# Gated cross-attention and mixture feed-forward: logits ahead of the output product, its bank changed, the reciprocal widened between two quads' exponentials

**Profile.** One profiled execution on the slowest core, in us unless ns is written; L12 is line 12 of the kernel. 1 busy time (PEld: TensorE's weight loads), 2 busy tenths in 40 slices (PEclk: granted clock), 3 DMA queues, 4 the chain that ended last, 5 costly groups with the idle time before them and its releaser, 6 DMA issues.

```text
span 754.0 us, 22434 instructions
## 1 busy us (share of the span) xinstructions
PE 712.4 (94%) x5988; PEld 433.6 (58%) x5988; DVE 609.1 (81%) x1546; ACT 545.2 (72%) x1930; POOL 586.5 (78%) x873
## 2 busy tenths in 40 slices
PE   6898999999999999999759899999999999999997
PEld 4566777776777777776524344444444444444443
DVE  7999999999999999999749677667776766777653
ACT  5797999999999999999614455565555556555553
POOL 3667978788987878878716788888888888888886
PEclk9899999999999999999859899999999999999999
DMA  9421222222222222222058598888899888889983
GB/s 353 138 67 47 68 63 65 63 64 59 68 61 69 57 70 57 70 61 62 8 128 199 128 214 204 194 204 199 205 224 219 196 194 204 200 198 228 217 199 94
DMA packets 69680, 102.17 MB, mean 136 GB/s; under 512 B 16896, under 2 KB 52096, under 8 KB 69120
## 3 DMA queue, kind: packets, MB, share of 16 engines
q1 hardware_dynamic: 68624, 96.99, 52.8%
q10 hardware_dynamic: 1008, 4.59, 1.5%
HBM read 96.31 MB, written 5.24 MB: 135 GB/s over the span
## 4 chain that ended last, share of the span: by engine, by line
PE 66%; DVE 15%; ACT 8%; issue 6%; DMA 2%; POOL 1%; DVEq 1%; ACTq 0%; POOLq 0%; SPq 0%
PE ps L524 7%; PE ps L525 7%; PE ps L526 7%; PE ps L540 7%; PE ps L541 7%; PE ps L542 7%; ACT soft L625 4%; PE ps L440 4%; PE ps L363 3%; DVE negmax L885 2%; PE ps L418 2%; PE ps L397 2%; PE ps L375 2%; DVE sums L865 2%; PE ps L455 2%
## 5 line engine op out<-in xcount | busy, mean ns | idle before, releaser
L1172 POOL TENSOR_TENSOR hid_lo<-hid,hid_hi 128x512 f16<-128x512 f32 x256 | 293.3, 1160 | 78.6 <-ACT hid_hi L699 69.5
L699 ACT CAST hid_hi<-hid 128x512 f16<-128x512 f32 x256 | 157.0, 618 | 164.4 <-DVE hid L1017 164.2
L1017 DVE SCALAR_TENSOR_TENSOR hid<-ps,gates_wide 128x512 f32<-128x512 f32 x256 | 176.1, 689 | 110.9 <-PE ps L526 75.2
L625 ACT ACTIVATE soft<-ps,negmax 128x77 f32<-128x77 f32 x512 | 158.4, 337 | 10.5 <-DVE negmax L885 9.2
L1122 POOL TENSOR_TENSOR wmain<-soft,prob_g 128x512 f32<-128x512 f32 x64 | 76.1, 1189 | 57.1 <-ACT soft L625 53.8
L625 ACT ACTIVATION_READ_ACCUMULATOR soft<-ps,negmax 128x1 f32 x512 | 111.1, 217 | 0.0
L524 PE MATMUL ps<-x_hi,keys_hi 128*128 128x512 f16 x256 | 98.9, 386 | 0.0
L525 PE MATMUL ps<-x_lo,keys_hi 128*128 128x512 f16 x256 | 98.9, 386 | 0.0
L526 PE MATMUL ps<-x_hi,keys_lo 128*128 128x512 f16 x256 | 98.8, 386 | 0.0
L540 PE MATMUL ps<-hid_hi,values_hi 128*128 128x512 f16 x256 | 97.8, 382 | 0.7 <-ACT hid_hi L699 0.5
L541 PE MATMUL ps<-hid_hi,values_lo 128*128 128x512 f16 x256 | 97.7, 382 | 0.0
(11 more groups left out here) (156 smaller groups left out, 1533.8 us busy)
## 6 DMA issues: line engine op xcount, KB each, us to landing
gates_wide<-gates_dram SPq DMA_DIRECT2D x256, 256.0 KB, 7.5
mask_in<-in_mask SPq DMA_DIRECT2D x64, 128.0 KB, 2.1
ctxT<-in_ctx SPq DMA_DIRECT2D x64, 102.5 KB, 2.0
probT<-in_fsideT SPq DMA_DIRECT2D x64, 64.0 KB, 1.9
out<-keys_raw SPq DMA_DIRECT2D x16, 256.0 KB, 8.0
prob_g<-in_fside SPq DMA_DIRECT2D x64, 38.5 KB, 1.8
x_all<-in_x SPq DMA_DIRECT2D x1, 1280.0 KB, 16.1
keys_raw<-in_keys ACTq DMA_DIRECT2D x1, 1024.0 KB, 10.7
```

What stands on the lines that cost most here:

```text
L625: v = act.activation(soft[:, p, h * KEYS:(h + 1) * KEYS], ps[:, bank_lg[r], (h - 4 * r) * KEYS:(h - 4 * r + 1) * KEYS], ACT.Exp, bias=negm ...
L699: act.copy(hid_hi[:, f % RING, :], hid[:, f % LAG, :]).then_inc(hhi_ready, 1)
L1017: dve.scalar_tensor_tensor(hid[:, f % LAG, :], ps[:, bank_u[f % UP], :], 0.0, gates_wide[:, f, :], ALU.max, ALU.mult).then_inc(hid_ready, 1)
L1172: pool.tensor_tensor(hid_lo[:, f % RING, :], hid[:, f % LAG, :], hid_hi[:, f % RING, :], ALU.subtract).then_inc(hlo_ready, 1)
```

**Starting point.**

- time, median of 3 runs (lowest to highest): 752.99 us (752.58 to 753.5)
- the profiled execution: its own time, its span: 755.77 us, 754.0 us
- busy in the whole span: TensorE, VectorE, ScalarE, GpSimd: 712.4, 609.1, 545.2, 586.5 us
- busy in the stretch 300 to 330 us (attention loop): the same: 29.55, 29.01, 29.49, 23.86 us
- busy in the stretch 450 to 600 us (feed-forward): the same: 150.00, 104.40, 85.59, 124.39 us
- last logits of attention, first feed-forward product: about 352 us, 382 us

**Reference program.**

```python
def attention(query, ctx, prob, mask):
    q, k, v = heads(query @ wq + bq), heads(ctx @ wk + bk), heads(ctx @ wv + bv)
    logits = einsum("bhqd,bhkd->bhqk", q, k) / sqrt(8) + (1 - mask) * -1e9
    attn = softmax(logits, axis=-1) * prob[:, None]
    return merge(einsum("bhqk,bhkd->bhqd", attn, v)) @ wo + bo

def experts(x):
    gates = sigmoid(x @ expert_sel.T)
    gate_full = gates where it is among the top 4 of its row, else 0
    scores = relu(einsum("nd,edf->nef", x, keys)) * gate_full[:, :, None]
    return einsum("nef,efv->nv", scores, values)

x = x + tanh(g_xattn) * attention(layernorm(x), ctx, prob, mask)
x = x + tanh(g_ffn) * experts(layernorm(x))
```

**Change tried.** TensorE issues a sequence's logits ahead of the output product of the sequence three steps older; that product is written to the bank of the transposed weights (`bank_p`) instead of the values' bank, and the waits for that bank's readers move with it. ScalarE widens the reciprocal of the row sums (`rexp`) after the first quad's exponentials instead of ahead of them. VectorE takes the first two row maxima directly behind the row sums, and the reciprocal and the residual after them. The second layer norm's statistics are taken in the attention steps for the first 25 sequences alone, and for the other 39 in the second halves of the first two feed-forward groups; what follows from them (variance, root, offsets) moves from the first group to the third, and covers the sequences from 24 on instead of 20.

```diff
--- before.py
+++ after.py
@@ -49,9 +49,9 @@
 X_CUTS = [0, 4, 8, 16, 28, 44, 64]
 FILL = 3
 MID = 7
-FIRST = 20
+FIRST = 24
 SHARE = 5
-NORM_CUTS = [0, 4, 8, 16, 44, 84, 128]
+NORM_CUTS = [0, 4, 8, 16, 44, 88, 128]
 STRIP = 4 * DH
 CTX_COLS = KREM + KMAIN + P
 KWIDE = KEYS + KREM
@@ -389,7 +389,6 @@
                         pe.wait_ge(attn_w, 16)
                     after(pe, vremm_ready, u)
                     after(pe, oT_ready, u - 1)
-                    after(pe, x1_ready, u - 1)
                     pe.matmul(ps[:, bank_v, HALF * STRIP:HALF * STRIP + P], ctxT[:, slot, KREM + KMAIN:KREM + KMAIN + P], wv_sb[:],
                               start=True, stop=True)
                     for e in range(2):
@@ -414,6 +413,7 @@
 
                     pe.wait_ge(w_ready, u + 1)
                     after(pe, p_copied, u)
+                    after(pe, x1_ready, u - 1)
                     for c in range(4):
                         last = pe.transpose(ps[:, bank_p, c * P:(c + 1) * P],
                                             wmain[:, c, :], ident[:])
@@ -428,7 +428,6 @@
                     pe.wait_ge(vrem_ready, u + 1)
                     after(pe, vremm_ready, u + 1)
                     after(pe, oT_ready, u)
-                    after(pe, x1_ready, u)
                     o = HALF * STRIP + P
                     for turn_of in range(3):
                         for r in range(QUADS):
@@ -448,13 +447,13 @@
                         pe.wait_ge(magn_ready, 3)
                         pe.matmul(ps[:, bank_d, 3 * P:3 * P + 3], ones[:], magn[:], start=True, stop=True).then_inc(magn_shared, 1)
                     project_qk(t + 1, q, (slot + 1) % RING4, used4(1))
+                if batch(t):
+                    logits()
                 if batch(t - 3):
                     pe.wait_ge(oT_ready, t - 2)
                     pe.wait_ge(gated_w, 3)
-                    after(pe, vremm_ready, min(t - 1, B) if isinstance(t, int) else t - 1)
-                    pe.matmul(ps[:, bank_v, HALF * STRIP + P:HALF * STRIP + 2 * P], oT[:], wo_g[:], start=True, stop=True).then_inc(r_done, 1)
-                if batch(t):
-                    logits()
+                    after(pe, p_copied, min(t - 1, B) if isinstance(t, int) else t - 1)
+                    pe.matmul(ps[:, bank_p, 0:P], oT[:], wo_g[:], start=True, stop=True).then_inc(r_done, 1)
                 if batch(t - 1):
                     turn_d(t - 1, q)
                     project_v(t - 1, (slot - 1) % RING4)
@@ -516,6 +515,8 @@
                     pe.wait_ge(p_copied, B)
                     pe.wait_ge(d_copied, B)
                     pe.wait_ge(keys_split, 2 * (BLOCKS - 2))
+                if isinstance(i, int) and i == 0 and f == 2:
+                    pe.wait_ge(x1_ready, B)
                 if isinstance(i, int) and i == 0 and f == BLOCKS - 2:
                     pe.wait_ge(keys_split, 2 * BLOCKS)
                 after(pe, hid_ready, n - UP + 1)
@@ -654,14 +655,15 @@
                     after(act, qk_done, min(t + 1, B) if isinstance(t, int) else t + 1)
                     cols = slice(0 if batch(t + 2) else P, 2 * P if batch(t - 2) else P)
                     act.copy(ct[:, p, cols], ps[:, bank_c, 2 * P + cols.start:2 * P + cols.stop]).then_inc(ct_copied, 1)
+                if batch(t):
+                    after(act, rsum_ready, t - 1)
+                    after(act, w_ready, t - 1)
+                    exponentials(0)
                 if batch(t - 1):
                     act.wait_ge(rsum_ready, t)
                     after(act, ct_done, t + 3)
                     act.copy(rexp[:], rsum[:, q, :, None].broadcast_to([P, H, DH])).then_inc(rexp_ready, 1)
                 if batch(t):
-                    after(act, rsum_ready, t - 1)
-                    after(act, w_ready, t - 1)
-                    exponentials(0)
                     exponentials(1).then_inc(exp_done[0], 1)
                     act.wait_ge(shifted, t + 1)
                     o = soft[:, p, HALF * KEYS:H * KEYS]
@@ -717,8 +719,6 @@
                             copy_g(i + 1)
                     if group(i + 2):
                         if f == 11:
-                            if isinstance(i, int) and i == FIRST // TILES - 3:
-                                act.wait_ge(norm_ready[5], 1)
                             normed(i + 2)
 
             def extra(t):
@@ -747,6 +747,7 @@
             act.wait_ge(x1_ready, B)
             for i in range(3):
                 body(i, i % 2)
+            act.wait_ge(norm_ready[5], 1)
             with act.Fori(1, GROUPS // 2 - 2) as k:
                 body(k * 2 + 1, 1)
                 body(k * 2 + 2, 0)
@@ -863,28 +864,28 @@
                 if batch(t - 1):
                     dve.wait_ge(exp_done[1], t)
                     dve.tensor_reduce(sums[:, q, HALF:H], heads_of(soft[:, q, HALF * KEYS:H * KEYS]), AX.X, ALU.add).then_inc(sumb_ready, 1)
-                    dve.wait_ge(sumb_ready, t)
-                    dve.wait_ge(exp_done[0], t)
-                    after(dve, rexp_ready, t - 2)
-                    dve.reciprocal(rsum[:, q, :], sums[:, q, :]).then_inc(rsum_ready, 1)
-                if batch(t - 4):
-                    token_stats2(t - 4)
                 if isinstance(t, int) and t == SHARE:
                     dve.wait_ge(magn_shared, 1)
                     dve.wait_ge(q_ready, t + 2)
                     dve.tensor_scalar(magn_all[:], ps[:, bank_d, 3 * P:3 * P + 3], 1.0, None, ALU.mult).then_inc(magn_read, 1)
-                if batch(t - 3):
-                    b = bass.ds(t - 3, 1)
-                    dve.wait_ge(r_done, t - 2)
-                    dve.wait_ge(xb_ready, t - 2)
-                    dve.tensor_tensor(x_all[:, b, :].rearrange("p o d -> p (o d)"), ps[:, bank_v, HALF * STRIP + P:HALF * STRIP + 2 * P], xb[:, q, :],
-                                      ALU.add).then_inc(x1_ready, 1)
                 if batch(t):
                     for r in range(2):
                         dve.wait_ge(lg_done[r], t + 1)
                         dve.tensor_reduce(negmax[:, p, 4 * r:4 * r + 4],
                                           heads_of(ps[:, bank_lg[r], 0:4 * KEYS]),
                                           AX.X, ALU.max, negate=True).then_inc(max_ready[r], 1)
+                if batch(t - 1):
+                    dve.wait_ge(sumb_ready, t)
+                    dve.wait_ge(exp_done[0], t)
+                    after(dve, rexp_ready, t - 2)
+                    dve.reciprocal(rsum[:, q, :], sums[:, q, :]).then_inc(rsum_ready, 1)
+                if batch(t - 3):
+                    b = bass.ds(t - 3, 1)
+                    dve.wait_ge(r_done, t - 2)
+                    dve.wait_ge(xb_ready, t - 2)
+                    dve.tensor_tensor(x_all[:, b, :].rearrange("p o d -> p (o d)"), ps[:, bank_p, 0:P], xb[:, q, :],
+                                      ALU.add).then_inc(x1_ready, 1)
+                if batch(t):
                     for r in range(2, 4):
                         dve.wait_ge(lg_done[r], t + 1)
                         dve.tensor_reduce(negmax[:, p, 4 * r:4 * r + 4],
@@ -1028,17 +1029,22 @@
                     hidden(i, f)
                     if f == 10 and group(i - 1):
                         residual(i - 1, 1 - p, uses)
-                    if isinstance(i, int) and i == 0 and f == 9:
-                        dve.wait_ge(bn2_ready, B)
-                        variance(5)
-                    if isinstance(i, int) and i == 0 and f == 11:
-                        root_guess(5)
-                        root_better(5, 0)
-                    if isinstance(i, int) and i == 0 and f == 12:
-                        root_better(5, 1)
-                    if isinstance(i, int) and i == 0 and f == 13:
-                        root_better(5, 2)
-                        offsets(5, 13)
+                    if isinstance(i, int) and i < 2 and f >= BLOCKS // 2:
+                        first = FIRST + 1 + i * BLOCKS + (2 + i) * (f - BLOCKS // 2)
+                        for u in range(first, min(first + 2 + i, B)):
+                            token_stats2(u)
+                    if isinstance(i, int) and i == 2:
+                        if f == 8:
+                            dve.wait_ge(bn2_ready, B)
+                            variance(5)
+                        if f == 11:
+                            root_guess(5)
+                            root_better(5, 0)
+                        if f == 12:
+                            root_better(5, 1)
+                        if f == 13:
+                            root_better(5, 2)
+                            offsets(5, 13)
                     if group(i + 1):
                         if f == 0:
                             low_x(i + 1, 1 - p)
@@ -1072,6 +1078,8 @@
                     dve.wait_ge(late_in, 16)
                     magnitude(1, values_raw[:])
                     magnitude(2, selT)
+                if 3 <= t < FILL * UNROLL:
```

(12 more changed lines are left out.)

**Predicted.** The prediction took three full engines and their mutual waits to set the attention loop's pace, with ScalarE the bound after the change. Gains of 4.7, 0.7 and 0.5 us, together about 6 us, gave 747.3 us, range 742.5 to 752.

**Effect.** Change in run time: -1.6%.

The changed kernel takes 741.87 us (median of 4 runs, 739.47 to 742.04) against 752.79 us: a ratio of 0.9842, 95% interval 0.9821 to 0.9863.

What follows compares the result with a forecast made beforehand.

Steps and rivals of the forecast that it cites:

- the early steps: Attention steps before the 36 last, where VectorE keeps its statistics: a gain of 0.7 us in all.
- ScalarE as the new bound: Attention loop: ScalarE's work only changes its order, so it becomes the bound at about 5.18 us a step.
- The late 36 steps: The 36 last attention steps: a gain of 0.13 us each, 4.7 us together.
- The drained end: End of the attention part, where the statistics lie in the chain: a gain of 0.5 us.
- The way to the other side: Attention loop: reciprocal delays second quad, product awaits weights' copy; 0.1 us in each of 60 steps, 759 us; slower 0.13.
- the moved statistics cost nothing in the feed-forward part: Feed-forward part: 39 statistics move there, VectorE idles a third of the time, TensorE sets the pace; nothing charged.

**Why the prediction was wrong.**

The direction was right and the size was not: 5.7 us were forecast (747.3 from 752.99; the terms add up to 5.9), 10.9 came (741.87 from 752.79), and 741.87 lies under the range of 742.5 to 752. The step that failed is the one that took VectorE's load for the bound wherever VectorE keeps its statistics, and so gave the early steps only 0.7 us. What set the pace there was a ring of waits, and opening it shortened these steps as much as the late ones.

**The main cause of the gain.** The step was a ring: attention output on VectorE, output product on TensorE, logits behind it, first row maximum on VectorE, the rest of VectorE's step, attention output: 1.84 us to the first maximum and 3.45 us on, the 5.29 us of the step, and the product started 0.05 us after the attention output had ended. Putting the logits in front of the product, the product into another bank and the residual behind the first maxima opens it. Done alone in the old kernel, these bring the ordinary step from 5.29 to 5.15 us and the time to 746.08 us (ratio 0.9906, interval 0.9874 to 0.9938), 6.6 us of the 10.9. How much each of the three gives no run tells; in the changed kernel with the old bank the logits' place alone made 0.26 us a step (5.86 against 5.60 us). Moving the statistics alone left the ordinary step at 5.29 us: VectorE then waited 0.18 us for the logits.

**ScalarE as the new bound, at about 5.18 us: the size came out, the mechanism only in part.** The step measured 5.15 us, and the profile counts no idle time on ScalarE. The prediction's sum was 1.85 us of copies, 0.26 for the widened reciprocal and 3.07 from the first exponential on; the step from 309.77 to 314.93 us has 1.85, 0.19 and 3.12, so that two errors offset each other in part. And ScalarE is not alone: its wide exponential starts 0.03 us after VectorE's shift of the logits ends, in every step of the late loop, as it did before. In the changed kernel waits on three engines link up, from one copy of the queries (L647) to the one two steps later:

```profile
310.85 0.44 ACT L647 ACTIVATE qT<-ps,bias_qs 128x128 f32<-128x128 f32 x1
...
311.44 0.63 PE L409 MATMUL ps<-w,soft 128*128 128x128 f32 x4
...
315.03 0.80 PE L363 MATMUL ps<-kblk,qT 32*128 32x308 f32 x8
...
316.12 0.86 DVE L874 TENSOR_REDUCE negmax<-ps 128x4 f32<-128x308 f32 x2 [0.19 <-PE ps L375]
...
318.56 0.85 DVE L905 TENSOR_TENSOR soft<-ps,negmax 128x308 f32<-128x308 f32 x2
...
319.45 0.80 ACT L670 ACTIVATE soft<-soft 128x616 f32<-128x616 f32 x1
...
321.15 0.44 ACT L647 ACTIVATE qT<-ps,bias_qs 128x128 f32<-128x128 f32 x1
```

TensorE's transposes (L409) write the bank that this copy reads. The copy ends at 311.29, their weights load 0.11 us later, in every step of the late loop, and they start at 311.44. The logits (L363) follow, VectorE's first maxima wait 0.19 us for them, the shift (L905) ends at 319.41, the wide exponential (L670) starts at 319.45, and the copy comes again 10.30 us after the first one: two steps of 5.15. This new ring is read from the trace; no run opens it, so whether ScalarE alone would allow a shorter step is not shown.

**The late 36 steps, 4.7 us: right.** From the 29th wide exponential to the 64th, 35 steps, the traces have 5.1 us.

**The early steps, 0.7 us: the term that failed.** I took VectorE for the bound wherever it keeps its statistics, and so gave these steps almost nothing. They gained 5.2 us in the traces, start included: from step 14 to 28 every step is 5.15 us, though 25 of the 64 statistics are still taken up to step 27. These 15 steps make 2.7 us of it (79.9 us before, 77.3 after); the other 2.5 us lie in the start and the steps up to 13, and no run separates them. VectorE was busy nearly all the time (29.01 of 30 us before), but it was not what the step waited for; a full engine inside a ring looks the same as a full engine that sets the pace. The proof is the old kernel with logits first alone, which keeps all 64 statistics in the steps and has ordinary steps of 5.18 us in the early loop and 5.13 to 5.15 in the late one.

**The drained end, 0.5 us: too small, by how much is open.** From the last wide exponential to the first feed-forward product the traces have 15.2 us before and 12.3 after. TensorE's longest waits there, before (values' projection L393, products with the values L440):

```profile
370.16 0.46 PE L393 MATMUL ps<-w,ctxT 128*128 128x128 f32 x2 [2.13 <-DVE x_all L880]
...
377.47 0.65 PE L440 MATMUL ps<-wT,vrem 128*32 128x128 f32 x8 [2.77 <-DVE x_all L880]
```

and after (output product L456):

```profile
358.21 0.46 PE L456 MATMUL ps<-wo_g,oT 128*128 128x128 f32 x2 [1.26 <-ACT wT L633]
...
364.54 0.46 PE L456 MATMUL ps<-wo_g,oT 128*128 128x128 f32 x2 [2.63 <-ACT wT L633]
```

Before, TensorE waited 2.13 and 2.77 us for residuals, since the values' bank was read by them; the changed kernel has no such wait, and waits 1.26 and 2.63 us for the copy of the transposed weights instead, whose bank the product now takes. I had looked only at the statistics in the chain. How much of the 2.9 us is the change's is open, because TensorE's mean granted clock in this stretch was 0.68 before and 0.92 after (it fell from 2.4 to 1.2 GHz at about 371.8 us before and 366.5 after, each time behind such waits): four transposes of the weights (L418 of the kernel before) took 0.66 us at 365.40, ahead of the fall, and 1.11 us at 372.01, behind it.

**The way to the other side** (the reciprocal between the exponentials delays the second quad, the product waits for the weights' copy, 0.1 us a step and 759 us): neither cost anything in the loops. The product's weights waited 0.1 us in ten steps (the product's waits of 1.26 and 2.63 us lie at the drained end); with the reciprocal back in front the ordinary step was no shorter. The danger lay elsewhere, in the bank: with the product left in the values' bank the changed kernel took 764.73 us (steps of 5.60), and with it also in front of the logits 779.15 us (5.86), because the next values' projection waited 0.36 and 0.58 us a step for a residual that now comes late. The Trainium skill, "PSUM — Partial Sum Buffer", section "PSUM bank collisions raise a hardware error", says to guard PSUM by bank and quadrant and not by address; the kernels here keep such waits, and the 0.36 and 0.58 us a step are spent in them, though projection and product use different columns. No run here shows a collision.

**What the other parts brought.** With logits first alone the loops' turns stay at 5.45 us; with all parts they are 5.15, and the time falls from 746.08 to 741.87 us. Leaving out the move of the statistics gives 744.98 us (ratio 0.9882, interval 0.9851 to 0.9913), leaving out the reciprocal's move 744.26 (0.9869, 0.9829 to 0.9908); both intervals overlap with the full change's (0.9821 to 0.9863), so their shares are not told apart. That the moved statistics cost nothing in the feed-forward part, as the prediction had it, agrees with the traces: from its first product to the end they have 372.4 us before and 371.7 after.

**What to carry to other kernels.**

Where several engines are over 95% busy in a loop, the busy shares don't say which one sets the pace: follow one ring of waits from an instruction to the same one a step or two later, and look at every link for slack: does each instruction start as soon as the one ahead of it in the ring is done? That the parts add up to the step's length is no sign, since any way round does. To tell the ring from a full engine, take work off that engine alone: here 0.2 us less on VectorE left the ordinary step at 5.29 us. Then open the ring by order: what the ring needs first goes first on each engine, and what only follows (here the output product and the residual) goes behind it. When an instruction moves back in one engine's order, look at who shares its bank: a wait that was free may become the next ring.

**What the runs showed of the hardware.**

A loop's turn cost 0.17 to 0.30 us a turn in the kernel before and in the old kernel with logits first, 0.05 to 0.09 us in the changed kernel with the reciprocal back in front, and nothing in the changed kernel (5.15 us at the turns as elsewhere). In the old kernel with logits first, row sums to first maxima grew from 1.17 to 1.47 us there. In the changed kernel nothing stands between the two, and VectorE waits 0.20 us for logits there anyhow, which can hide such a delay; which of the two counts no run tells.

The mean time of a ScalarE exponential was 335 ns before and 454 in the changed kernel, where the profile counts no idle time on ScalarE, yet they still started 0.30 us apart: read the cost from the starts and not from the durations. What fills the longer duration no run shows.
